# Spreading the previous image's spectrum over slots 0 to 7 in a fused four-layer kernel

## The diff under test

The eight turned pieces of the preceding image's spectrum, and the ninth step that ends the last, were done two to a slot in slots 0 to 3 with the ninth in slot 4. Now there is one step in each of slots 0 to 7, with step 4 as a second in slot 3. The numbers in the ring of PSUM banks follow. The copy of the finished spectrum by ACT goes from slot 5 to slot 8, its store to DRAM from slot 6 to slot 9, the first copy of the image's own column transform (`copy_rows(b, 0)`) from slot 5 to slot 6, and the preceding image's output statistics on DVE from slot 3 to slot 10.

```diff
-            return (3 + 4 * n if n < 3 else 8 + 2 * n) + half
+            return ((2, 5, 8, 12, 15, 18)[n] if n < 6 else 8 + 2 * n) + half
+
+        def spec_step(s):
+
+            return s if s < 4 else s + 1
 
         def ring_t(k):
 
-            return (0, 1, 2, 5, 6, 9, 10, 13)[k]
+            return (0, 1, 4, 7, 10, 11, 14, 17)[k]
...
-                    if has_tail and s == 6:
+                    if has_tail and s == 9:
                         store_spec(b - 1)
...
-                    if has_tail and s < 5:
-                        spectrum(b - 1, 2 * s, ring_base(b))
+                    if has_tail and s < 8:
+                        spectrum(b - 1, spec_step(s), ring_base(b))
...
-                    if has_tail and s < 4:
-                        spectrum(b - 1, 2 * s + 1, ring_base(b))
+                    if has_tail and s == 3:
+                        spectrum(b - 1, 4, ring_base(b))
...
-                    if has_tail and s < 4:
-                        copy_cols(b - 1, 2 * s, ring_base(b) + ring_t(2 * s))
+                    if has_tail and s < 7:
+                        copy_cols(b - 1, spec_step(s), ring_base(b) + ring_t(spec_step(s)))
                     if has_v and 1 <= s <= UNITS:
                         copy_back(b, q, s - 1)
-                    if has_tail and s < 4:
-                        copy_cols(b - 1, 2 * s + 1, ring_base(b) + ring_t(2 * s + 1))
-                    if has_tail and s == 5:
+                    if has_v and s == 6:
+                        copy_rows(b, 0)
+                    if has_tail and s == 3:
+                        copy_cols(b - 1, 4, ring_base(b) + ring_t(4))
+                    if has_tail and s == 8:
                         copy_spec(b - 1)
...
-                    if has_v and s in (5, 9, 13):
+                    if has_v and s in (9, 13):
                         copy_rows(b, (s - 5) // 4)
...
-                    if has_tail and s == 3:
+                    if has_tail and s == 10:
                         image_statistics(b - 1, far)
```

## What the kernel has to compute

```python
x = x + shift(groupnorm(x))                   # layer 0: offsets from the image's mean
x = x + conv3x3(sign(groupnorm(x)), W) + b    # layer 1
for R, W, b in (layer2, layer3):              # x: (16, 224, 224, 32) f32
    v = rfft_rows(dct_columns(groupnorm(x)))[..., :32, :32]
    u = idct_columns(irfft_rows(einsum("ijab,ejab->eiab", R, v)))
    x = x + relu(u + groupnorm(x) @ W.T + b)
```

## Baseline

| what | value |
|---|---|
| median of 3 runs | 3697.39 us (3688.41 to 3705.35) |
| profiled execution, its own time | 3689.45 us |
| its span | 3687.8 us |
| PE busy over the span | 3025.0 us (82%) |
| DVE busy | 2731.0 us (74%) |
| ACT busy | 1507.8 us (41%) |
| one image of layers 0 and 1, from one copy of the spectrum (951.7 us) to the next (1064.0 us) | 112.3 us |

### Its profile

One profiled execution on the slowest core, in us unless ns is written; L12 is line 12 of the kernel. 1 busy time (PEld: TensorE's weight loads), 2 busy tenths in 40 slices (PEclk: granted clock), 3 DMA queues, 4 the chain that ended last, 5 costly groups with the idle time before them and its releaser, 6 DMA issues. The chain is left out here.

```text
span 3687.8 us, 59833 instructions
## 1 busy us (share of the span) xinstructions
PE 3025.0 (82%) x17264; PEld 1403.7 (38%) x17264; DVE 2731.0 (74%) x3908; ACT 1507.8 (41%) x2728; POOL 553.4 (15%) x1059
## 2 busy tenths in 40 slices
PE   0189888888899888899847888888888727999997
PEld 0034444443344444444444333333333316444443
DVE  3897887888878788886144776767676642999998
ACT  3476766676767666764352222222222223000000
POOL 2333322233233233321010000000000010000000
PEclk9988887897888888889767999999999857999998
DMA  5676665676676666764176555454545255999998
GB/s 148 174 228 211 203 195 184 205 223 204 204 215 199 185 199 207 223 188 133 70 140 274 235 201 235 200 235 200 236 199 237 114 120 170 343 384 388 386 379 296
DMA packets 255824, 808.76 MB, mean 219 GB/s; under 512 B 85466, under 2 KB 119774, under 8 KB 244724
## 3 DMA queue, kind: packets, MB, share of 16 engines
q1 hardware_dynamic: 163796, 370.64, 30.8%
q10 hardware_dynamic: 58368, 316.72, 22.0%
q0 software_dynamic: 33376, 118.13, 11.3%
HBM read 479.39 MB, written 329.56 MB: 219 GB/s over the span
## 5 line engine op out<-in xcount | busy, mean ns | idle before, releaser
L969 POOL DMA_DIRECT2D A_rin<-in_x x1008 | 507.4, 504 | 1151.6 <-DVE A_image L812 532.3
L1482 ACT ACTIVATE B_junk<-B_im,B_nk 128x896 bf16<-128x896 f32 x224 | 232.8, 1039 | 744.9 <-DVE B_im L1540 610.3
L472 PE MATMUL A_cps<-A_sign,A_cfull 128*128 128x448 bf16 x1344 | 409.8, 389 | 5.4 <-issue 5.4
L1733 PE MATMUL C_ring<-C_im,C_wnorm 128*128 128x448 f32 x896 | 387.8, 571 | 24.4 <-DVE C_ubuf L1790 19.4
L1400 PE MATMUL B_ring<-B_rout,b_k_rowf 128*64 128x512 f32 x896 | 306.6, 774 | 118.3 <-DVE B_rout L1533 118.3
L846 DVE SCALAR_TENSOR_TENSOR A_image<-A_cps,A_cbias,A_image 128x896 f32<-128x896 f32 x224 | 256.9, 1147 | 190.5 <-PE A_cps L472 187.3
L1428 PE MATMUL B_ring<-B_im,B_wnorm 128*128 128x448 f32 x896 | 384.9, 571 | 7.1 <-DVE B_wnorm L1511 4.8
L500 PE MATMUL A_aps<-a_k_ident,A_image 128*112 128x128 f32 x1792 | 286.6, 306 | 115.6 <-DVE A_image L846 85.2
L1540 DVE SCALAR_TENSOR_TENSOR B_im<-B_ring,B_im 128x896 f32<-128x896 f32 x224 | 239.1, 1085 | 183.8 <-PE B_ring L1438 182.2
L477 PE MATMUL A_cps<-A_sign,A_cedge 32*32 32x448 bf16 x1344 | 369.6, 384 | 0.0
L479 PE MATMUL A_cps<-A_sign,A_cedge 32*32 32x448 bf16 x1344 | 369.4, 384 | 0.0
(11 more groups left out here) (198 smaller groups left out, 3720.7 us busy)
## 6 DMA issues: line engine op xcount, KB each, us to landing
A_rin<-in_x POOLq DMA_DIRECT2D x1008, 112.0 KB, 3.8
A_rin<-in_x SPq DMA_DIRECT2D x1008, 112.0 KB, 3.6
x2s<-A_image ACTq DMA_DIRECT2D x112, 896.0 KB, 4.8
B_im<-x2s SPq DMA_DIRECT2D x112, 896.0 KB, 10.1
x3s<-B_im ACTq DMA_DIRECT2D x112, 896.0 KB
C_im<-x3s SPq DMA_DIRECT2D x112, 896.0 KB, 13.1
out<-C_rout ACTq DMA_DIRECT2D x192, 256.0 KB
out<-C_rout ACTq DMA_DIRECT2D x192, 192.0 KB
```

The lines of the kernel that those rows point to most:

```text
L472: return nc.tensor.matmul(banks[:, s, 0:LPN], cfull[:, tap, :], lines(n, s, slice(0, P), 0, tap), start=(tap == 0), stop=(tap == 2), skip_ ...
L969: pool.dma_start(rin[slot][32 * i:32 * i + 32, :], rows[:, first * C:(first + CHQ) * C]).then_inc(in_lower[slot], 16)
L1733: nc.tensor.matmul(slot(add_place(e))[:, lane % 2, 0:2 * SIZE], wnorm[par][:], im[par][:, EVN * e:EVN * (e + 1)].rearrange("p (m s) -> p s ...
```

## Expected

TensorE was taken to set the pace from slot 0 to slot 7. From 3697 us, 49 us of waits came off and 25 us of statistics went on: 3673, said as 3677 with a little kept back for ScalarE; range 3640 to 3718.

## On the chip

New time over old: 0.986, so faster.

The changed kernel took 3645.52 us (median of 4 runs, 3619.74 to 3671.81) against 3700.41 us before (4 runs, 3688.41 to 3705.35), a ratio of 0.986 with a 95% interval of 0.981 to 0.991. A second set with another ten runs of it took 3682.82 us (3644.17 to 3697.46) against 3699.7 us (13 runs), a ratio of 0.994 (0.991 to 0.998). So it is faster, by 1.4% in the first set and 0.6% in the second, and both intervals leave out 1; over both sets the medians are 3667 us (14 runs) and 3700 us (17 runs), a gain of about 33 us. Single runs of the changed kernel scatter by 78 us, more than the gain.

The account below looks back on a forecast made before the run.

Parts of the forecast that it names:

- the one that was dismissed: Slots 0 to 7: little expected from smoothing the spectrum steps, as TensorE is just as full in the receiving slots 5, 6, 7.
- The 49 us of waits: TensorE's waits for ScalarE's copies of the turned spectrum go: 3.3 us an image, 49 us at most over 15 images.
- The 25 us for the statistics: Output statistics moved from slot 3 to busy slot 10 cost their whole chain: 15 x 1.67 = 25 us.
- The way to a slower kernel: Spectrum store falls into slots 9 and 10: if 4 us an image, 3733 us; slower by over 0.5% given 0.22.

## Review

### Why the prediction was right in its sum and wrong in most of its terms

The forecast was 3677 us, faster by half a per cent or a little more; 3645.5 us was measured, and about 3667 us with a second set of runs, against 3700 before. Direction and size hold. The terms do not: that the size agrees is luck.

**The main cause is the one that was dismissed.** The forecast expected little from spreading the spectrum's steps, because TensorE stood at 5.90 of 5.90 and 6.10 of 6.10 us in two of the slots that receive them (it calls them 5 and 7; from one convolution addition to the next they are slots 4 and 6), just as full as in slots 0 to 3. Full is not the same as setting the pace. In the old order VectorE waited for TensorE's convolutions 9.7 and 12.0 us an image in slots 0 to 3 (two spectrum steps each), and not at all from there to slot 9. In both profiled executions of that order slots 4 and 6 took 5.84 and 5.97 us in every image, while VectorE was busy 5.77 and 5.90 us of them. TensorE was busy there because it ran ahead: by the trace a convolution ended 0.04 us before its addition in slot 4, and 4.7 to 6.3 us before it in slot 8. In slots 8 and 9 TensorE then stood idle for 3.1 to 3.4 us an image, waiting for VectorE's additions. The change moves steps from where TensorE sets the pace into that room and uses it up: a convolution ends at most 0.3 us before its addition in slot 8, and TensorE has no idle time in slots 8 and 9.

Averaged over 26 images of the old and 39 of the new order, slots 0 to 3 went from 36.3 to 27.2 us and slots 4 to 7 from 25.0 to 30.4 us, a net 3.7 us an image. They do not come from the statistics that left slot 3: with these put back slots 0 to 7 took 57.8 us, against 57.5 us in the changed kernel. The mean granted clock from slot 0 to slot 7 was 0.865 in the old order and 0.868 in the new one, and between single executions at nearly equal clocks the difference stays: slots 0 to 7 took 59.9 us at 0.877 in the old order against 56.9 us at 0.878 in the new one, and 62.5 us at 0.853 against 58.1 us at 0.856. With all of the change but the spread the kernel took 3693 us against 3698, no gain, and slots 0 to 3 stayed at 35.9 us; in runs taken beside that, with all of it but the move of the statistics, it took 3672 us. With layers 2 and 3 left out the new order took 1836 us against 1867.

**The 49 us of waits did not go.** TensorE's waits for ScalarE's copy of the turned spectrum were to vanish when two steps no longer follow each other in a slot. In the same 900 us they went from 26.4 us to 37.6 us. By the code the transposes still share two PSUM banks with the spectrum's pieces, and the turning back now queues behind a copy in more slots: 33 such waits instead of 17.

**The 25 us for the statistics were charged to the wrong thing.** The forecast charged the move of the statistics to slot 10 with all of their 1.67 us, because VectorE was busy 8.13 of 9.10 us there. Slot 10 did grow, by 2.5 us an image. But with the statistics put back to slot 3 it still took 8.5 us instead of 8.7: VectorE then waited for the loads of the shifted tiles. With the store of the spectrum moved behind the last loads it fell to 7.1 us with the statistics in it. So the store's place is worth 1.6 us there, and while the store is in front the statistics fill time that the late loads leave. What makes up the 0.9 us from the old 6.2 to 7.1 us was not tried.

**The way to a slower kernel was named rightly and priced too high.** It was the store of the spectrum meeting slots 9 and 10, where VectorE waits for loads, at 4 us an image and 3733 us in all. It happened, at 1.6 us an image. The store and the first-half loads are issued one after the other by SyncE. In one image with the statistics put back, the store's eight issues ran from 1069.10 to 1073.16 us and the next load was issued at 1073.49. VectorE began on each of two tiles 0.08 us after SyncE's half had landed, having waited 2.75 and 1.25 us; the half that GpSimd loads had landed 4.9 and 5.7 us before. So what came late is what stands behind the store in SyncE's order. The Trainium skill, page "DMA: Bandwidth & Descriptors", section "Queues, rings and completion order", says that on each DMA engine the descriptors of one issuing row are consumed in ring order. No run here shows that this cost anything beyond the late issue: the first load behind the store took 3.8 us from issue to landing, where the median of such loads in that execution is 3.5 us.

The sum per image is -9.1 + 5.4 + 2.5 - 0.2 = -1.4 us, times 15 images about 21 us. Measured were 30 us for the two layers and 33 us for the kernel; the difference lies within the scatter of single executions. Open is why moving the store late, which saves 1.6 us in slot 10, left the kernel at 3662 us: in its profiled execution slots 0 to 7 ran at a lower granted clock (0.84) and took 59.7 us instead of 57.5.

### What to carry to other kernels

A full engine does not always set the pace: look for stretches whose length does not vary from repeat to repeat, find the engine whose work equals that length, and look for the idle time of the others a little later. How long a result lies ready before it is used (here 0.04 us in one slot, 5 us four slots later) tells the same directly. Work is worth moving from where its engine sets the pace to where it runs ahead. And when a change delays a store, look at which loads stand behind it in the same queue.

### What the runs showed of the hardware that was not expected

Layer 2 runs the same instructions in the same order in all these kernels, but took 1145.0 us in the profiled execution of the kernel before (granted clock 0.92 in 2000 to 2900 us) and 1110.8 to 1120.2 us in the five other profiled executions of whole kernels (0.95 to 0.96), one of them of a kernel that gained nothing. So 28 us can stand in a stage that nobody touched, nearly as much as the gain itself: a pair of single profiles would have put the gain into the wrong layer. What makes the clock differ was not found. The record of the granted clock in these traces holds only the levels 0.50 and 1.00, that is 1.2 and 2.4 GHz; the Trainium skill, page "TensorE: Matmul & The Clock Gate", section "Part 1: The HAM clock gate", lists these two in its table.
